# Four message-passing layers on one core: edge groups taken in pairs, and the add into the accumulator two groups behind

### What is the reference?

```python
h = jnp.maximum(_layernorm(x, axis=-1), 0.0)
h0, h1 = _fctp_scalar_attr(x0, x1, z, W_l1_0, W_l1_1)         # per node
w = jax.nn.silu(edge_features @ W_fc1 / np.sqrt(NEF)) @ W_fc2 / np.sqrt(RN)   # per edge
e0, e1 = h0[edge_src], h1[edge_src]                            # gather
m0a = w0 * e0 * y0
m0b = w3 * jnp.einsum('eui,ei->eu', e1, y1) / np.sqrt(3.0)
m1a = (w1 * e0)[:, :, None] * y1[:, None, :]
m1b = w2[:, :, None] * (e1 * y0[:, :, None])
ns = jax.ops.segment_sum(concatenate([m0a, m0b]), edge_dst)    # sum per node
nv = jax.ops.segment_sum(concatenate([m1a, m1b]), edge_dst)
x = x + c_s * skip + c_x * fctp(ns, nv, z, W_l2_0, W_l2_1)
```

### What does the change do?

All four layers are unrolled eight times instead of four. TensorE and ScalarE work by pairs of groups: TensorE issues f1 of g+2 and g+3, f2 of g+2, a of g, the transposes of g+4 and g+5, f2 of g+3, a of g+1. VectorE's `add` in the body of group g takes group g-2 from the same half of PSUM, and two empty matmuls stand in for the first two. The feature preparation runs four groups ahead. There are four gather buffers to a layer instead of two, and eight edge-row buffers instead of four; the two added gather buffers lie in the accumulator's tail (layers 0 and 1), over the output weights of layers 0 and 1 (layer 2), and in freed work space (layer 3). GpSimd's waits on M and A are set back to match, and layer 2's wait for each gather's landing is dropped. The number of loop rounds is now the number of groups divided by eight, rounded up. The arithmetic of a group is unchanged.

```diff
-SB0, SB1 = 102, 144
-SBU = (1, 1, 1, 1)
-NT0 = 49
-SLOOP = NT0 * sum(SBU)
+SB0, SB1 = 102, 140
+NT0 = 25
+SLOOP = NT0 * 8
+
+
+NMIN, NMAX = NT0 + 1, 31
...
+        TT = [[r0[:, u * w:(u + 1) * w] for u in range(8)] for w in (G * RA, G * RA, G * RB, G * RA)]
+        TU = [four(r0[:, 1152 + i * G * 32:1152 + (i + 1) * G * 32], 32) for i in range(2)]
+        TW = [[four(x, 64) for x in (tt0, r1[:, 512:768] if l == 2 else r0[:, 1408:1664])] for l in range(4)]
+        ty = four(r1[:, 512:768], 64)
+        HH = [[r1[:, 0:512], r0[:, 1664:2176]]] * 2 + [[r1[:, 0:256], r1[:, 256:512]]] * 2
+        MS = [[r2[:, i * w:(i + 1) * w] for i in range(2)] for w in (G * 384, G * 384, G * 480, G * 384)]
+        ga = [ACC[:, NB * 3 * BN + i * G * D:NB * 3 * BN + (i + 1) * G * D] for i in range(2)]
+        gw = [WOA[:, i * G * D:(i + 1) * G * D] for i in range(2)]
+        g3 = [r0[:, 1664:2304], r2[:, 3072:3712]]
+        GB = [[four(t, D) for t in gb + x] for x in (ga, ga, gw, g3)]
...
-        psH, psT = bank(4), bank(5)
-        psTb = bank(5).bitcast(BF16)
-        psHH = [bank(4)[:, 0:256], bank(5)[:, 256:512]]
+        psP = bank(5)
+        psT = [bank(4)[:, 0:256].bitcast(BF16), bank(4)[:, 256:512].bitcast(BF16)]
+        psU = [bank(4)[:, 0:256], bank(5)[:, 0:256]]
+        psV = [t[:, 0:128].bitcast(BF16) for t in psU]
+        psQ = [[bank(4)[:, 256:512], bank(5)[:, 256:512]], [bank(5)[:, 256:512], bank(4)[:, 256:512]]]
...
                 def follow(i, u):
-                    eng.wait_ge(e.A, i * 4 + (u + 2))
+                    eng.wait_ge(e.A, i * 8 + (u + 1))
                     eng.sem_inc(s_sep, 1)
 
-                def gather(i, u):
-                    idx = TT[u][:, 0:G * R].rearrange("p (t f) -> p t f", t=G)
-                    eng.wait_ge(e.L[u], i * 16 + 16)
-                    eng.wait_ge(e.M, i * 4 + (u + 3))
+                def gather(i, u, first=False):
+                    idx = TT[l][u].rearrange("p (t f) -> p t f", t=G)
+                    eng.wait_ge(e.L[u // 2], i * 32 + 32)
+                    eng.wait_ge(e.M, i * 8 + (u + 1))
                     eng.sem_inc(s_sep, 1)
+                    if first:
+                        follow(i, u)
                     for t in range(G):
                         eng.indirect_dma_start(
-                            out=GB[u % 2][:, t, :], out_offset=None, in_=HT[:, :],
+                            out=GB[l][u % 4][:, t, :], out_offset=None, in_=HT[:, :],
                             in_offset=bass.IndirectOffsetOnAxis(ap=idx[:, t, vc:vc + 1].bitcast(I32), axis=0))\
-                           .then_inc(e.H[u % 2] if l == 2 and t == G - 1 else e.G[u % 2], 16)
+                           .then_inc(e.G[u % 4], 16)
 
...
+                    if u % 2 == 0:
+                        follow(i, u)
+                    place(TB, lambda q: st[:, q, POSC:POSC + 1].bitcast(I32), st, s_bs[u % 4])
+
+                eng.wait_ge(s_az, l + 1)
                 if l < 2:
                     with eng.Fori(0, NT0) as i:
-                        for u in range(4):
-                            follow(i, u)
+                        for u in range(8):
                             scatter(i, u)
                             gather(i, u)
                 with eng.Fori(NT0 if l < 2 else 0, n) as i:
-                    for u in range(4):
-                        if l != 2:
-                            follow(i, u)
-                        gather(i, u)
-                        if l == 2:
-
-                            eng.wait_ge(e.G[u % 2], i * 96 + (u // 2 * 48 + 48))
+                    for u in range(8):
+                        gather(i, u, u % 2 == 0)
...
-                def edge_t(i, u, d):
-                    u2, c = (u + d) % 4, (u + d) // 4
-                    ef = TT[u2][:, 0:G * R].rearrange("p (t f) -> p t f", t=G)
-                    eng.wait_ge(e.L[u2], i * 16 + (16 * c + 16))
-                    if not (isinstance(i, int) and i * 4 + u + d == 0):
-                        eng.wait_ge(e.E, i * 4 + (u + d))
-                    if l >= 2 and d == 3:
-                        eng.wait_ge(e.S, i * 4 + (u + 3))
-                    if l != 2:
-                        if d == 3:
-                            eng.wait_ge(e.D, i * (4 * ND) + (u + 1) * ND)
-                        else:
-                            eng.wait_ge(s_xp, min(l, 2) + 1)
+                n = eng.value_load(NI[b][0:1, 0:1], min_val=NMIN, max_val=NMAX)
+
+                def tfeat(i, u, d):
+
+                    g, k = u + d, (u + d) % 2
+                    if l == 2:
+                        eng.wait_ge(e.L[g % 8 // 2], i * 32 + (32 * (g // 8) + 32))
+                    elif not isinstance(i, int):
+                        eng.wait_ge(e.D, i * (8 * ND) + (u + 1) * ND)
+                    elif g == 0:
+                        eng.wait_ge(s_xp, min(l, 2) + 1)
+                    if not isinstance(i, int) or g >= 2:
+                        eng.wait_ge(e.E, i * 8 + (g - k))
+                        if l >= 2:
+                            eng.wait_ge(e.S, i * 8 + (g - k))
                     eng.sem_inc(s_sep, 1)
+                    x = XS[g % 4]
...
                 def edge_f1(i, u, d):
-                    q = (u + d) % 2
-                    eng.wait_ge(e.E, i * 4 + (u + d + 1))
-                    if not (isinstance(i, int) and i * 4 + u + d == 0):
-                        eng.wait_ge(e.S, i * 4 + (u + d))
+                    g, q = u + d, (u + d) % 2
+
+                    eng.wait_ge(e.E, i * 8 + (g - q + 2 if l >= 2 else g + 1))
+                    if not (isinstance(i, int) and g - (q if l >= 2 else 0) == 0):
+                        eng.wait_ge(e.S, i * 8 + (g - q if l >= 2 else g))
                     eng.sem_inc(s_sep, 1)
                     if l < 2:
-                        m = eng.matmul(psH[0:hid, :], FB[l][:, :], ET[q].bitcast(BF16)[0:6 * kf_, 0:GE], start=True, stop=True)
+                        m = eng.matmul(psP[0:hid, :], FB[l][:, :], ET[q].bitcast(BF16)[0:6 * kf_, 0:GE], start=True, stop=True)
...
                 def edge_f2(i, u, d):
-                    q = (u + d) % 2
-                    eng.wait_ge(e.S, i * 4 + (u + d + 1))
-                    eng.wait_ge(e.M, i * 4 + (u + d + 3))
+                    g, q = u + d, (u + d) % 2
+                    eng.wait_ge(e.S, i * 8 + (g + 1))
+                    eng.wait_ge(e.M, i * 8 + (g + 3))
...
                 def edge_a(i, u):
                     q = u % 2
-                    ms = MS[q][:, 0:G * nm].rearrange("p (t f) -> p t f", t=G)
-                    eng.wait_ge(e.M, i * 4 + (u + 5))
-                    eng.wait_ge(e.N, i * 4 + (u + 5))
-                    eng.wait_ge(e.V, i * 4 + (u + 1))
+                    ms = MS[l][q][:, 0:G * nm].rearrange("p (t f) -> p t f", t=G)
+                    eng.wait_ge(e.M, i * 8 + (u + 5))
+                    eng.wait_ge(e.N, i * 8 + (u + 5))
+                    eng.wait_ge(e.V, i * 8 + (u + 2))
...
-                edge_t(0, 0, 0)
-                edge_t(0, 0, 1)
-                edge_t(0, 0, 2)
+                if l == 2:
+                    for x in range(NEV):
+                        eng.wait_ge(s_hd[x], all_stored(2)[x])
+                tfeat(0, 0, 0)
+                tfeat(0, 1, 0)
                 edge_f1(0, 0, 0)
-                edge_f1(0, 0, 1)
+                edge_f1(0, 1, 0)
+                tfeat(0, 2, 0)
+                tfeat(0, 3, 0)
                 edge_f2(0, 0, 0)
+                edge_f2(0, 1, 0)
 
                 eng.wait_ge(s_az, l + 1)
-                eng.matmul(psA[1][0:ch, 0:nch * BN], ACC[0:1, 0:ch], ACC[0:1, 0:nch * BN], start=True, stop=True).then_inc(e.A, 1)
+                for q in range(2):
+                    eng.matmul(psA[q][0:ch, 0:nch * BN], ACC[0:1, 0:ch], ACC[0:1, 0:nch * BN], start=True, stop=True)\
+                       .then_inc(e.A, 1)
                 with eng.Fori(0, n) as i:
-                    for u in range(4):
-                        edge_f2(i, u, 1)
+                    for u in (0, 2, 4, 6):
                         edge_f1(i, u, 2)
+                        edge_f1(i, u + 1, 2)
+                        edge_f2(i, u, 2)
                         edge_a(i, u)
-                        edge_t(i, u, 3)
-
-                eng.wait_ge(e.T, n * 4 + 3)
-                eng.wait_ge(e.F1, n * 4 + 2)
-                eng.wait_ge(e.F2, n * 4 + 1)
-                eng.wait_ge(e.E, n * 4 + 2)
-                eng.wait_ge(e.S, n * 4 + 2)
+                        tfeat(i, u, 4)
+                        tfeat(i, u + 1, 4)
+                        edge_f2(i, u + 1, 2)
+                        edge_a(i, u + 1)
...
                 with eng.Fori(0, n) as i:
-                    for u in range(4):
-                        edge_n(i, u)
+                    for u in (0, 2, 4, 6):
                         edge_e(i, u, 2)
+                        edge_e(i, u + 1, 2)
+                        if l >= 2:
```

(101 more changed lines are left out.)

149 lines of the change are left out of this document (81 added, 68 removed).

### What does the profiler show before the change?

The page is one execution under the profiler, slowest core; times in us unless marked ns, Lnnn a source line. Parts: engine busy times, 40 slices in busy tenths (PEclk is TensorE's granted clock), DMA queues, the critical chain, the costliest instruction groups (busy, mean ns, idle before and its releaser), DMA issues. The chain is left out here.

```text
span 7838.9 us, 149128 instructions
## 1 busy us (share of the span) xinstructions
PE 5409.1 (69%) x37177; PEld 4655.2 (59%) x37177; DVE 4800.5 (61%) x14397; ACT 3752.6 (48%) x12787; POOL 4188.6 (53%) x4257
## 2 busy tenths in 40 slices
PE   0167667767745777777776488888888867766676
PEld 0046666666635666666665367667767646655565
DVE  9545555555625555555554257877878556666665
ACT  0035555555523555555553145555555455566554
POOL 1446666666662665666666335555555145555553
PEclk9998888888867888888887689999999888899988
DMA  4312222222221222222222222222222222222222
GB/s 130 109 47 58 58 58 58 58 59 58 58 59 42 58 58 58 58 57 58 58 58 57 55 63 62 66 65 64 67 65 67 60 62 61 62 62 62 61 58 56
DMA packets 599535, 487.65 MB, mean 62 GB/s; under 512 B 303215, under 2 KB 526953, under 8 KB 599195
## 3 DMA queue, kind: packets, MB, share of 16 engines
q0 software_dynamic: 189232, 317.11, 14.6%
q1 hardware_dynamic: 383156, 151.87, 8.0%
q10 hardware_dynamic: 27063, 17.73, 0.7%
HBM read 410.36 MB, written 75.56 MB: 62 GB/s over the span
## 5 line engine op out<-in xcount | busy, mean ns | idle before, releaser
L628 POOL DMA_INDIRECT WK<-HT,WK x3328 | 3263.3, 981 | 2030.9 <-issue 1344.3
L854 PE MATMUL PS<-WK 128*128 128x123 f32 (+1 forms) x21632 | 3129.5, 312 | 3.3 <-issue 2.0
L854 PEld LDWEIGHTS PS<-WK 128*128 128x128 f32 (+1 forms) x21632 | 2978.6, 223 | 212.3 <-issue 179.1
L1027 ACT ACTIVATE WK<-WK 128x64 f32<-128x64 f32 x9984 | 2473.6, 334 | 338.9 <-DVE WK L1451 236.2
L1407 DVE TENSOR_TENSOR ACC<-ACC,PS 128x369 f32 (+1 forms) x832 | 475.7, 572 | 1769.0 <-remote 1474.2
L545 POOL DMA_INDIRECT TB<-WK x782 | 826.2, 1057 | 1161.9 <-remote 507.2
L820 PE MATMUL PS<-WK,FB 72*100 72x512 bf16 (+1 forms) x420 | 187.4, 446 | 900.3 <-ACT WK L995 806.0
L995 ACT ACTIVATE WK<-PS 72x512 bf16<-72x512 bf16 (+1 forms) x420 | 248.3, 591 | 1160.3 <-remote 1017.2
L837 PE MATMUL PS<-F,WK 100*128 100x192 f32 x3344 | 654.1, 339 | 11.0 <-ACT WK L1008 8.4
L820 PEld LDWEIGHTS PS<-WK,FB 72*100 72x100 bf16 (+1 forms) x420 | 53.4, 127 | 1011.6 <-issue 1011.6
L837 PEld LDWEIGHTS PS<-F,WK 100*128 100x128 f32 x3344 | 540.9, 192 | 34.4 <-ACT WK L1008 9.0
(11 more groups left out here) (214 smaller groups left out, 6262.5 us busy)
## 6 DMA issues: line engine op xcount, KB each, us to landing
WK<-HT,WK POOLq DMA_INDIRECT x3328
WK<-TA SPq DMA_DIRECT2D x636, 72.0 KB
WK<-TB SPq DMA_DIRECT2D x212, 144.0 KB
WK<-in_ea SPq DMA_DIRECT2D x23, 612.0 KB
TA<-WK POOLq DMA_DIRECT2D x23, 612.0 KB, 5.0
WK<-in_eb SPq DMA_DIRECT2D x392, 32.0 KB
TB<-WK POOLq DMA_INDIRECT x782
WK<-in_eb SPq DMA_DIRECT2D x24, 512.0 KB
```

The source lines that it names most:

```text
L628: eng.indirect_dma_start(out=GB[u % 2][:, t, :], out_offset=None, in_=HT[:, :], in_offset=bass.IndirectOffsetOnAxis(ap=idx[:, t, vc:vc + 1 ...
L854: m = eng.matmul(psA[q][0:ch, k * BN:(k + 1) * BN], ms[:, t, k * ch:(k + 1) * ch], OH[q][:, t, :], start=(t == 0), stop=(t == G - 1))
L1027: m = eng.activation(m4[:, t, 96 + vb * c:160 + vb * c], tt_[q][:, t, :], ACT.Copy, scale=tb[:, t, y1 + c:y1 + c + 1])
```

### What were the times without the change?

| what | before |
| --- | --- |
| median of 3 runs | 7889.32 us |
| profiled execution | 7840.73 us, span 7838.9 us |
| TensorE matmul, weight load busy | 5409.1 us (69%), 4655.2 us (59%) |
| VectorE busy | 4800.5 us (61%) |
| GpSimd busy | 4188.6 us (53%) |
| ScalarE busy | 3752.6 us (48%) |
| granted TensorE clock, mean | 0.874 |
| gather DMAs of GpSimd (L628) | 3328, mean 981 ns |
| scatter DMAs of GpSimd (L545) | 782, mean 1057 ns |
| VectorE idle before the add (L1407) | 1769.0 us over 832 adds |

### What happened to the run time?

New time over old: 1.2848, so slower.

The changed kernel takes 10120.44 us (median of 10 runs, 10083.25 to 10148.07), against 7873.72 us for the kernel before (7845.0 to 7911.09): a ratio of 1.2848 with a 95% interval of 1.2819 to 1.2877. It is 2247 us slower, where 7150 us was predicted.

The account below looks back on a forecast made before the run. Floors were to bound it: GpSimd at 6.4 us a group in layers 0 and 1, TensorE and VectorE busy time in layers 2 and 3. Nine tenths of about 820 us saved gave 7150 us, range 6820 to 7600.

Parts of the forecast that it names:

- The add waits for the sums of the group just before: Edge loops, layer 0: VectorE idles 2.75 us before each add, waiting for the previous group's sums; groups take 8.2 us.
- the engines go round one ring: Edge loops: TensorE, ScalarE and VectorE wait on each other in a cycle, one group at a time; no engine is full.
- opening the ring: Edge loops: adds take sums two groups old and the eviction hides behind an f2 and an `edge_a`, removing waits.
- the floor of GpSimd is 6.4 us a group: Layers 0 and 1: gathers at 1.27 us each and a scatter at 1.3 us set the least time a group.
- Four gather buffers take the landing off the path: Edge loops: with four gather buffers, the landing of gathers no longer delays a group; no separate size given.
- Half the loop ends go: Edge loops: half of the loop ends disappear; no separate size given.
- about 820 us in all: Saving over all layers: 416 x 1.2 + 208 x 0.6 + 208 x 0.95 us, of which nine tenths was counted.
- the sizes expected: Time a group after the change: 7.0 us in layers 0 and 1, 6.6 in layer 2, 5.9 in layer 3.
- The other side: Edge loops: `edge_a` to eviction is real TensorE work at low clock, order gains nothing; 8010 us, slower given 0.07.
- a bubble between the two f1: Pairs of groups: a gap of at least 0.59 us, one eviction, between their two f1, added in 208 pairs.
- the 7.3 us between the sums and the eviction: Layer 0: time from `edge_a` (1511.79 us) to the transposes' eviction (1519.09 us), taken as waiting, or by the rival as work.

### Why was the prediction wrong?

**The main cause.** While GpSimd issues gathers back to back, the updates of TensorE's semaphores are held, most of them until 1 to 2 us after the last gather's issue. The change lets GpSimd wait for the sums once in two groups, and for the messages of the group four back instead of two, so a burst is eight gathers (ten indirect DMAs with the scatters of layers 0 and 1) instead of four, and TensorE's pair order ends the second group's sums and the next pair's f1 in the middle of it. The update of f1, which came 0.02 and 0.01 us behind f1's recorded end in layers 2 and 3 (medians), then came 5.98 and 7.93 us behind it. With GpSimd's waits of before put back, and nothing else, the changed kernel took 7737.11 us, 1.0048 of the kernel before on the same chip (7702.48), where the whole change took 1.2848 of it (10120.44 against 7873.72): the loss of 2247 us lies in that.

**The add waits for the sums of the group just before; the engines go round one ring.** This is the step that failed. The wait was there, 1769 us before the adds, but it was read as TensorE's order. It was, for the most part, an update held while GpSimd gathered: by the moments of the updates in the trace, some 1370 us of it lie between the recorded end of the sums and their update. The kernel before with one gather a group instead of four, its order unchanged, took 5777.15 us instead of 7702.48, and the idle time before its adds fell to 109 us; how much of that is owed to GpSimd's own lighter work is not separated. So opening the ring by order had nothing to win: with the old pacing put back, pairs and an add two groups behind gave 7737.11 against 7702.48.

**No work is added, and the floor of GpSimd is 6.4 us a group.** The first is right by the busy times (VectorE 4760 us after, 4800 before). The second was never reached in a run with all gathers (8.2 us a group in layer 0 with the old pacing put back), and it took GpSimd as an engine beside the path, with a cost of its own issue time. Its gathers cost TensorE's consumers as well: an activation that stood 6 us behind its f1 in layer 2 while GpSimd issued eight gathers stood 0.7 us behind it with four and a pause.

**Four gather buffers take the landing off the path.** The gathers did run ahead: none waits in the stretch of 1500 to 2000 us, in layer 0. But freedom for GpSimd, which the prediction counted as a gain without a cost, was the harm, and turned a missing gain into a loss; its waits in the kernel before had been the gaps in which the updates of TensorE got through.

**Half the loop ends go, about 820 us in all, nine tenths of it taken.** Of this gain nothing was seen in any run with four gathers a group. In the changed kernel with one gather a group (6949.92 us) layers 0 to 3 ran at 7.3, 7.1, 5.95 and 5.5 us a group, near the sizes expected (7.0, 7.0, 6.6, 5.9), but that is luck: those had been expected with every gather kept. The old order with one gather a group gave 4.7, 5.05, 6.0 and 4.7.

**The other side: TensorE's work is real at the low clock, a bubble between the two f1, 8010 us.** The side was right, the mechanism wasn't, and the size was 2100 us short. It took the 7.3 us between the sums and the eviction as either waiting on order or slow work, and left out a third reading: work done, and its word held back. That could be seen in the trace of the kernel before: the updates of the sums, the transposes and f2 arrived together, between 1518.92 and 1519.08 us, although the three had ended, as recorded, at 1514.71, 1514.93 and 1516.29. The timeline of the kernel before around it (L801 the transposes, L837 f2, L628 the last of four gathers, L1407 the add):

```profile
1514.54 0.39 PE L801 MATMUL PS<-identb,WK 128*72 128x128 bf16 x4
...
1514.77 1.52 PE L837 MATMUL PS<-F,WK 100*128 100x192 f32 x8
...
1516.73 0.95 POOL L628 DMA_INDIRECT WK<-HT,WK  x1 [0.30 <-issue]
...
1519.06 0.54 DVE L1407 TENSOR_TENSOR ACC<-ACC,PS 128x369 f32 x1 [3.21 <-remote]
```

The bubble was not measured by itself. With one gather a group f1's update was still up to 1.90 us late (90th percentile, layers 0 and 1), but the sums' was held alike, and both came 0.93 to 1.00 us (medians) after the last issue of a burst of two scatters and two gathers: that is the hold again, not the bank that both f1 share.

The low clock made it worse, as an effect. How much time that cost was not taken apart. Two windows of one microsecond in layer 2 of the changed kernel (bounds, length, busy us of TensorE's matmuls and weight loads, VectorE, ScalarE, GpSimd, granted clock, DMA share, GB/s):

```profile
7022.00:7023.00 1.00, 0.00 (x0) 0.00 (x0) 0.25 (x1) 0.00 (x0) 0.73 (x1) 1.00 0.29 82
...
7024.00:7025.00 1.00, 0.00 (x0) 0.00 (x0) 1.00 (x4) 0.84 (x3) 0.00 (x0) 0.50 0.00 0
```

TensorE's last matmul ended at 7018.11 us; the clock went from 1.00 (2.4 GHz) to 0.50 (1.2 GHz) within the 7 us of waiting, and stood so when work came back. In the same cycle one group's sums (32 matmuls), which began at the lower level (0.50 up to 7009 us, 1.00 from 7010 us), took 5.21 us, and the next, wholly at the higher level, 3.65 us. The mean granted clock of the run fell to 0.767 (0.874 before), and was 0.846 with the pacing put back.

The Trainium skill says on its page "Perfetto Trace Analysis", in the section "Tensor Engine Instruction (MATMUL, LD_WEIGHTS)", that a matmul's update is pushed once PSUM acknowledges the write, and that its way to the other engines lies outside the bar. The traces agree that the bar's end is not the release: f1's update came 7.93 us behind it in layer 3 (median).

**What stays open.** Whether the acknowledgement of PSUM or the update on its way is what is held. Whether GpSimd's issue or the transfers that it starts hold it: a burst's last packets end some 1.25 us after its last issue, and f1's late updates come 0.12 to 0.76 us after those packets (medians by layer of the changed kernel), so both fit. Why a burst of two holds nothing and one of four does. Gathers spaced apart, or in bursts of two, with all four kept, were not tried.

### What carries over to other kernels?

Where TensorE's consumers wait for "remote", compare the recorded end of the matmul with the moment of its semaphore update: if the update comes just after GpSimd's last indirect DMA of a burst, the engine that seems off the path sets it. Before giving GpSimd more buffers and fewer waits, ask what TensorE must report during the longer burst; how many stand in a burst moved the time more here than the order of TensorE's work (eight gathers or four: 1.285 or 1.005 of the kernel before; pairs or single groups, at four: 1.005). To know if a ring of waits is one of order, take the suspected holder's work away in the old kernel first.

### What did the runs show of the hardware that was not expected?

- Four indirect DMAs issued in a row, about 1.25 us apart, are enough to hold, and scatters count among them. In the changed kernel with one gather a group, a burst of two gathers held nothing (95 of 95 updates within 0.2 us behind the second), and one of two scatters and two gathers held all but 2 of 380 from its third start on. In the kernel before 82% of TensorE's updates came within 0.2 us after one gather had been started, some 15% after two, 2% or fewer after three and four. The late updates of the transposes come 0.99 to 1.11 us after the last issue ends in the kernel before, and f1's 1.36 to 2.00 us in the changed one (medians by layer); about a fifth of the late ones in the changed kernel came before that end, the sums of layer 2 just at it (median 0.07 us before).
- ScalarE's and VectorE's updates were over 1 us late in at most 0.2% of cases in the same bursts, and their work kept its pace (twelve scalings of ScalarE took 2.97 us inside one, and outside). By "Perfetto Trace Analysis" of the Trainium skill, section "DVE / Act Engine Instruction (TENSOR_ADD, Activation, etc)", their bars end when the update is pushed, so that a delay ahead of the push would show as a longer bar; none did.
- Bytes matter little: gathers of 32-byte rows, 58 MB in all instead of 317, held f1's update by 5.81 us in layer 2, 5.98 with whole rows, and the kernel took 9772.55 us. One scatter out of SBUF alone did not hold: 97% of updates behind it were prompt.
- The Trainium skill says on "SBUF — State Buffer", in the section "Who interferes with whom", that TensorE and ScalarE never wait on anyone. For their own work the trace agrees (the sums of one group, 32 matmuls, took 3.65 us inside a burst, at the full clock); but those who wait for TensorE did wait while GpSimd gathered: with bursts of eight gathers the kernel took 1.2848 of the time of the kernel before, with four 1.0048.
